# A bidirectional GRU step: transpositions in column tiles, and normalised inputs stored by token

### What does this kernel compute?

```python
def _gru_dir(x, wih, whh, bih, bhh, reverse):
    if reverse:
        x = jnp.flip(x, 1)
    gx = jnp.einsum('blc,gc->blg', x, wih) + bih
    def step(hprev, gxt):
        gh = hprev @ whh.T + bhh
        r = jax.nn.sigmoid(gxt[:, :h] + gh[:, :h])
        z = jax.nn.sigmoid(gxt[:, h:2 * h] + gh[:, h:2 * h])
        n = jnp.tanh(gxt[:, 2 * h:] + r * gh[:, 2 * h:])
        hn = (1.0 - z) * n + z * hprev
        return (hn, hn)
    _, ys = jax.lax.scan(step, h0, jnp.swapaxes(gx, 0, 1))
    out = jnp.swapaxes(ys, 0, 1)
    return jnp.flip(out, 1) if reverse else out

xn = _layernorm(x, ln_g, ln_b)
xz = jnp.einsum('bhwc,dc->bhwd', xn, w_in).reshape(B, H * W, -1)
x_inner, z = jnp.split(xz, 2, axis=-1)
# two bidirectional GRUs, one on x_inner and one on its flip: four chains of 256 steps
y = jax.nn.silu(fwd + bwd) * jax.nn.silu(z)
return x + jnp.einsum('bld,cd->blc', y, w_out).reshape(B, H, W, C)
```

### What was edited?

`x_norm_t` is stored with the tokens outside and the 16 images inside. The matmuls of the reset and update gates read their tokens from it directly, so `x_step`, its copies on GpSimd and two semaphores go. The candidate's input matmuls take 8 tokens x 16 images as one contiguous stretch. Each of the two transpositions in a step is issued as three matmuls of 32 weight columns, each to its own 32 partitions of PSUM, instead of one with 96. On VectorE two waits in front of one product change their order. The writer of `x_norm_t` ahead of the recurrence and the reader behind it use the new layout.

```diff
--- before.py
+++ after.py
@@ -140,7 +140,7 @@
         v_exp = arena[:, 0:4 * 2 * PAIRS * 2 * HD].rearrange("p (j v) -> p j v", j=4)
         mix_out = arena[:, 11536:11536 + FREQS // CORNERS * C]
         x_spat = arena[:, 11536:11536 + TILES * C].rearrange("p (t c) -> p t c", c=C)
-        x_norm_t = sb("x_norm_t", [P, IMAGES, TOK])
+        x_norm_t = sb("x_norm_t", [P, TOK, IMAGES])
 
         ident = sb("ident", [P, P])
         zeros = sb("zeros", [P, BANK])
@@ -886,7 +886,7 @@
                         for h in range(HALVES):
                             half = slice(h * P, (h + 1) * P)
                             op = act.activation(
-                                x_norm_t[0:C, i, half].rearrange("p (r w c) -> p r w c", w=2, c=WS),
+                                x_norm_t[0:C, half, i].rearrange("p (r w c) -> p r w c", w=2, c=WS),
                                 T_BANKS[(turn - 2) % 4][0:C, half].rearrange("p (w r c) -> p r w c", w=2, c=WS), ACT.Identity,
                                 bias=cols[:, GL_B:GL_B + 1], scale=cols[:, GL_G:GL_G + 1])
                         op.then_inc(placed, 1)
@@ -924,15 +924,13 @@
         stride = BANK // cols_n
         natural = "p (c b) -> p c b"
         h_t = work[:, :, 0:cols_n].rearrange("p j (c b) -> p j c b", b=IMAGES)
-        x_step = work[:, :, 64:64 + 2 * IMAGES].rearrange("p j (d b) -> p j d b", d=2)
         kept, less = (scratch[:, 512 + q * cols_n:512 + (q + 1) * cols_n].rearrange(natural, b=IMAGES) for q in range(2))
         cand = scratch[0:C, 512 + 2 * cols_n:512 + 3 * cols_n].rearrange(natural, b=IMAGES)
         reset, update, gated = (scratch[:, q * C:(q + 1) * C] for q in range(3))
         R_PS, Z_PS, N_PS = (bank[q][:, 0:C] for q in range(3))
         ZT = bank[3][0:C, 0:cols_n].rearrange(natural, b=IMAGES)
         PRE = [bank[4 + q][0:C, :].rearrange("p (t c b) -> p t c b", t=stride, b=IMAGES) for q in range(2)]
-        banks_clear, x_ready, x_used, r_done, z_done = (
-            sem("gr_banks_clear"), sem("gr_x"), sem("gr_x_used"), sem("gr_r"), sem("gr_z"))
+        banks_clear, r_done, z_done = sem("gr_banks_clear"), sem("gr_r"), sem("gr_z")
         factors_ready, update_ready, gated_ready, pre_done, cand_ready = (
             sem("gr_factors"), sem("gr_update"), sem("gr_gated"), sem("gr_pre"), sem("gr_cand"))
         zt_done, parts_ready, ht_ready, saved = (
@@ -941,35 +939,21 @@
         with nc.Block() as block:
             @block.gpsimd
             def _(pool):
-                def stage(s, j):
-
-                    pool.tensor_copy(x_step[0:C + 1, j, 0, :], x_norm_t[0:C + 1, :, bass.ds(s, 1)].rearrange("p b o -> p (b o)"))
-                    pool.tensor_copy(x_step[0:C + 1, j, 1, :], x_norm_t[0:C + 1, :, bass.ds(s * -1 + (TOK - 1), 1)].rearrange("p b o -> p (b o)"))\
-                        .then_inc(x_ready, 1)
-
-                for s in range(2):
-                    stage(s, s)
-
                 def step(s, turn, ahead):
                     odd = turn % 2
                     pool.wait_ge(ht_ready, s + 1)
                     pool.tensor_copy(hist[:, 0, :, bass.ds(s, 1), :].rearrange("p h o b -> p h (o b)"), h_t[0:C, 1 - odd, 0:2, :])
                     pool.tensor_copy(hist[:, 1, :, bass.ds(s * -1 + (TOK - 1), 1), :].rearrange("p h o b -> p h (o b)"),
                                      h_t[0:C, 1 - odd, 2:4, :]).then_inc(saved, 1)
-                    if ahead(2):
-                        pool.wait_ge(x_used, s + 1)
-                        stage(s + 2, odd)
-
                 recurrence(pool, step, turns=4)
 
             @block.tensor
             def _(pe):
-                def inputs(j, gate, out):
+                def inputs(s, gate, out):
 
                     for c in range(CHAINS):
-                        op = pe.matmul(out[32 * c:32 * c + IMAGES, :], x_step[:, j, c // 2, :],
-                                       gru_wx[:, c, gate * C:(gate + 1) * C], start=True, stop=False, skip_group_check=True)
-                    return op
+                        pe.matmul(out[32 * c:32 * c + IMAGES, :], x_norm_t[:, s if c < 2 else TOK - 1 - s, :],
+                                  gru_wx[:, c, gate * C:(gate + 1) * C], start=True, stop=False, skip_group_check=True)
 
                 def hidden(state, gate, out, start, stop):
 
@@ -981,20 +965,19 @@
                 def inputs_n(c, q, first):
 
                     forward = c < 2
-                    token = first if forward else first * -1 + (TOK - stride)
+                    token = first if forward else TOK - stride - first
                     slots = PRE[q][:, :, c, :] if forward else PRE[q][:, ::-1, c, :]
-                    pe.matmul(slots, gru_wx[:, c, 2 * C:3 * C], x_norm_t[:, :, bass.ds(token, stride)].rearrange("p b t -> p t b"),
-                              start=(c == 0), stop=False, skip_group_check=True)
-
-                def prepare(j):
-
-                    inputs(j, 0, R_PS)
-                    inputs(j, 1, Z_PS).then_inc(x_used, 1)
+                    tokens = x_norm_t[:, token:token + stride, :]
+                    pe.matmul(slots, gru_wx[:, c, 2 * C:3 * C], tokens, start=(c == 0), stop=False, skip_group_check=True)
+
+                def prepare(s):
+
+                    inputs(s, 0, R_PS)
+                    inputs(s, 1, Z_PS)
 
                 pe.wait_ge(banks_clear, 5)
                 for c in range(CHAINS):
                     inputs_n(c, 0, 0)
-                pe.wait_ge(x_ready, 1)
                 prepare(0)
                 hidden(kept, 0, R_PS, False, False)
 
@@ -1008,13 +991,18 @@
                     if 2 <= t < 2 + CHAINS and ahead(stride - t):
                         inputs_n(t - 2, 1 - turn // stride, s + (stride - t))
                     pe.wait_ge(gated_ready, s + 1)
-                    pe.matmul(PRE[turn // stride][:, t, :, :], gated, pick[:, :], start=False, stop=True,
-                              skip_group_check=True).then_inc(pre_done, 1)
+                    for quad in range(C // 32):
+                        rows_q = slice(quad * 32, (quad + 1) * 32)
+                        op = pe.matmul(PRE[turn // stride][rows_q, t, :, :], gated[:, rows_q], pick[:, :], start=False, stop=True,
+                                       skip_group_check=True)
+                    op.then_inc(pre_done, 1)
                     pe.wait_ge(update_ready, s + 1)
-                    pe.matmul(ZT, update, pick[:, :], start=True, stop=True).then_inc(zt_done, 1)
+                    for quad in range(C // 32):
+                        rows_q = slice(quad * 32, (quad + 1) * 32)
+                        op = pe.matmul(ZT[rows_q, :, :], update[:, rows_q], pick[:, :], start=True, stop=True)
+                    op.then_inc(zt_done, 1)
                     if ahead(1):
-                        pe.wait_ge(x_ready, s + 2)
-                        prepare(1 - odd)
+                        prepare(s + 1)
                         pe.wait_ge(parts_ready, 2 * s + 1)
                         hidden(kept, 0, R_PS, False, False)
 
@@ -1046,8 +1034,8 @@
                     odd = turn % 2
                     dve.wait_ge(factors_ready, 2 * (s + 1))
                     dve.tensor_tensor(gated, reset, N_PS, ALU.mult).then_inc(gated_ready, 1)
+                    dve.wait_ge(zt_done, s + 1)
                     at_least(dve, saved, s - 1)
-                    dve.wait_ge(zt_done, s + 1)
                     dve.tensor_tensor(kept[0:C, :, :], ZT, h_t[0:C, odd, :, :], ALU.mult).then_inc(parts_ready, 1)
                     dve.wait_ge(cand_ready, s + 1)
                     dve.scalar_tensor_tensor(less[0:C, :, :], ZT, -1.0, cand, ALU.add, ALU.mult).then_inc(parts_ready, 1)
@@ -1091,7 +1079,7 @@
                             for h in range(HALVES):
                                 half = slice(h * P, (h + 1) * P)
                                 op = pe.matmul(Z_BANK[odd][0:C, q * TOK + h * P:q * TOK + (h + 1) * P], gru_z[:, q, :],
-                                               x_norm_t[:, bass.ds(k, 1), half].rearrange("p o (r w c) -> p w (o r) c", w=2, c=WS),
+                                               x_norm_t[:, half, k].rearrange("p (r w c) -> p w r c", w=2, c=WS),
                                                start=True, stop=True)
                         op.then_inc(gate_done, 1)
                     if live(2):
```

### What does the profiler show before the change?

One profiled execution on the slowest core, in us unless ns is written; L12 is line 12 of the kernel. 1 busy time (PEld: TensorE's weight loads), 2 busy tenths in 40 slices (PEclk: granted clock), 3 DMA queues, 4 the chain that ended last, 5 costly groups with the idle time before them and its releaser, 6 DMA issues. The chain is left out here.

```text
span 1198.0 us, 43113 instructions
## 1 busy us (share of the span) xinstructions
PE 1063.2 (89%) x18494; PEld 792.3 (66%) x18494; DVE 628.5 (52%) x2108; ACT 485.0 (40%) x1423; POOL 408.5 (34%) x1192
## 2 busy tenths in 40 slices
PE   2999999888886988999999999999999998878898
PEld 1999867576764655666666666666666666744557
DVE  8444653599996454333333333333333333978651
ACT  0122553577774435333333333333333333535243
POOL 6000021488886221333233333332233332643420
PEclk9999999999999997999999999999999999979999
DMA  5500000000000000000000000000000000041101
GB/s 198 125 1 1 1 1 1 1 2 2 2 2 1 1 1 3 3 4 3 4 3 4 4 4 3 3 4 3 3 4 4 4 3 3 1 60 25 38 14 40
DMA packets 13468, 17.52 MB, mean 15 GB/s; under 512 B 8873, under 2 KB 11676, under 8 KB 12926
## 3 DMA queue, kind: packets, MB, share of 16 engines
q1 hardware_dynamic: 12522, 12.49, 4.4%
q10 hardware_dynamic: 756, 2.28, 0.5%
HBM read 11.42 MB, written 1.57 MB: 11 GB/s over the span
## 5 line engine op out<-in xcount | busy, mean ns | idle before, releaser
L956 POOL COPY arena<-work 96x32 f32<-96x32 f32 x256 | 53.2, 208 | 390.0 <-DVE work L1055 390.0
L1051 DVE TENSOR_TENSOR scratch<-bank,work 96x64 f32<-96x64 f32 x256 | 56.6, 221 | 192.9 <-PE bank L1014 192.9
L1029 ACT ACTIVATE scratch<-bank 128x96 f32<-128x96 f32 x256 | 64.4, 251 | 230.4 <-PE bank L977 230.4
L1048 DVE TENSOR_TENSOR scratch<-scratch,bank 128x96 f32<-128x96 f32 x256 | 65.0, 254 | 142.4 <-ACT scratch L1029 138.5
L977 PE MATMUL bank<-gru_wh,scratch 128*16 128x96 f32 x4096 | 134.8, 249 | 0.6 <-DVE scratch L1051 0.6
L970 PE MATMUL bank<-gru_wx,work 128*16 128x96 f32 x4096 | 134.7, 249 | 0.0
L977 PE MATMUL bank<-gru_wh,work 128*16 128x96 f32 x4096 | 134.4, 249 | 0.0
L1011 PEld LDWEIGHTS bank<-pick,scratch 128*96 128x96 f32 x512 | 72.0, 165 | 78.3 <-DVE scratch L1048 66.0
L1011 PE MATMUL bank<-pick,scratch 128*96 128x64 f32 x512 | 90.3, 258 | 35.7 <-DVE scratch L1048 35.7
L977 PEld LDWEIGHTS bank<-gru_wh,scratch 128*16 128x16 f32 x4096 | 75.9, 95 | 41.2 <-DVE scratch L1051 40.4
L1034 ACT ACTIVATE scratch<-bank 96x64 f32<-96x64 f32 x256 | 56.4, 220 | 104.8 <-PE bank L1011 104.8
(11 more groups left out here) (163 smaller groups left out, 2017.8 us busy)
## 6 DMA issues: line engine op xcount, KB each, us to landing
arena<-in_mix_b SPq DMA_DIRECT2D x8, 216.0 KB, 9.1
arena<-arena SPq DMA_DIRECT2D x36, 48.0 KB
arena<-in_x_nat ACTq DMA_DIRECT2D x4, 384.0 KB, 5.1
x<-in_x_win SPq DMA_DIRECT2D x1, 1536.0 KB
out_x<-x SPq DMA_DIRECT2D x8, 192.0 KB, 1.9
mix_w<-in_mix_w SPq DMA_DIRECT2D x1, 1296.0 KB, 12.4
gru_wih<-in_gru_wih SPq DMA_DIRECT2D x2, 432.0 KB
conv_k<-in_conv_k ACTq DMA_DIRECT2D x1, 672.0 KB, 8.0
```

The lines of the kernel that those rows point to most:

```text
L1029: act.activation(reset, R_PS, ACT.Sigmoid).then_inc(factors_ready, 1)
L1048: dve.tensor_tensor(gated, reset, N_PS, ALU.mult).then_inc(gated_ready, 1)
L1051: dve.tensor_tensor(kept[0:C, :, :], ZT, h_t[0:C, odd, :, :], ALU.mult).then_inc(parts_ready, 1)
```

### How long did it take before?

| what | value |
|---|---|
| median time of 3 runs | 1198.25 us (1198.08 to 1198.37) |
| the profiled execution's own time | 1199.8 us |
| span of the profiled execution | 1198.0 us |
| PE busy | 1063.2 us (89%), 18494 instructions |
| DVE, ACT, POOL busy | 628.5 (52%), 485.0 (40%), 408.5 us (34%) |
| mean granted TensorE clock | 0.981 of full speed |
| candidate's input matmuls, L986, 128 columns | x256, mean 416 ns of one |
| hidden-state matmuls, L977, 96 columns | mean 249 ns of one |
| transposition of `gated`, L1011, and of `update`, L1014 | x512 each, mean 258 and 248 ns of one |
| GpSimd's wait for the new state, L956 | 390.0 us idle before it |

### Did it help?

New time over old: 0.9614, so faster.

The kernel with the change takes 1152.24 us (median of 4 runs, 1151.52 to 1153.22) against 1198.31 us for the kernel before on the same chip: ratio 0.9614, 95% interval 0.9597 to 0.9631, so 46.1 us less.

What follows compares the result with a forecast made beforehand. The prediction took one dependent chain in the recurrence, no engine, as the bound. From 1198 us it took 15 (transpositions, net of wait order) and 8 (candidate reads), added 1 (strided access): 1176 us, range 1158 to 1195.

Steps and rivals of the forecast that it cites:

- the order of VectorE's waits: Ahead of VectorE's product of state and transposed update gate: the exchanged waits may return 20 ns per step, a cost.
- the second transposition decides: Late in each step: whatever makes TensorE's second transposition end sooner moves both inputs of the next reset gate.
- The column tiles: Both transpositions per step: loading from about 560 to 240 ns, VectorE 80 ns sooner; net of waits 0.06 x 256 = 15 us.
- contiguous reads: Candidate's input matmuls: contiguous tokens save 0.06 of the 0.07 us they add to a step, x 128 = 8 us.
- The removed GpSimd copies: GpSimd's staging copies in the recurrence are off the chain, so removing them gives 0.
- The layout's cost elsewhere: Gate matmuls behind the recurrence and the normalisation access x_norm_t with a stride: 1 us back.
- The strongest way to slower: Twelve small TensorE instructions issue-bound or serialised, wait order adds latency: 0.04 us per step net, 1208 us; slower 0.12.

### Why was the prediction wrong?

The prediction was 1176 us (1158 to 1195), 22 us faster; measured were 1152.2 us, 46 us faster. The direction was right, and so was the place: most of the gain lies between the second transposition and VectorE's product, where a sooner start moves the next reset gate. But one term of the sum had the wrong sign, and that term turned out to be the largest single part of the result.

**The step that failed: the order of VectorE's waits.** Ahead of the product of state and transposed update gate VectorE waits for two semaphores (counters that one engine raises and another waits for), one counted up by the second transposition (late) and one by GpSimd's saving of the state (early). The prediction took the exchange of the two waits as a cost of 0.02 us per step, 5 us in all. Exchanged alone in the kernel before, they made it 19.0 us faster: 1179.3 against 1198.3 us. The gap between the modelled end of the transposition and the product fell from 0.11 to 0.04 us, and every step became 0.07 us shorter. Before, the wait for the transposition was an instruction of its own ahead of the product, 21 ns long with 45 ns between it and the product; exchanged, the product carries that wait itself. The forecast term of +5 us against -19.0 us measured accounts for the whole distance between the forecast 1176 and the measured 1152; the other terms missed by about 2 us each in opposite directions, and that they cancel is luck. The trace of the kernel before had hinted at it: in the same step VectorE follows ScalarE's sigmoid by 702.67 - (702.38 + 0.25) = 0.04 us, and the tanh follows the first transposition by 703.39 - (702.98 + 0.38) = 0.03 us, but this one product comes 0.11 us after its releaser. The prediction saw that the second transposition decides and didn't ask why VectorE was slower to follow it than others are.

**The main causes in a row.** From the kernel before, each part added to the last: the exchanged waits 1198.3 to 1179.3 (-19.0), the token layout with direct reads 1179.3 to 1170.7 (-8.6), the column tiles 1170.7 to 1152.2 (-18.5). The shares hold for this order alone: put first, the tiles gave only 6.0 us. All three act on one chain: sigmoid, `gated`, two transpositions, product, next reset gate.

**The column tiles: about the sum expected, by other parts.** Forecast were 0.08 us less until VectorE in each of 256 steps, 20 us; measured are 18.5 us, when the exchanged waits and the new layout are already in. That the sum fits is in part luck: one kind of step gave more than 0.08 us, the other less. The weight loads of both transpositions fell from 0.53 to 0.32 us a step, where 0.56 to 0.24 had been forecast. In steps without candidate matmuls the tiles gave 0.11 us: the six loads of a transposition last 0.15 us together where two of 96 columns lasted 0.24, and the second transposition ends 1.02 instead of 1.14 us after the reset sigmoid. In steps with candidate matmuls they gave only 0.05 us, because those still use 96 columns and the tile loads behind them wait until 0.07 us ahead of their modelled end. This cost was in no term of the prediction. With the candidate matmuls in tiles as well it went away: 1143.4 us, and all steps took 1.94 us. The Trainium skill, "TensorEngine Tiling (Array Packing)", Key Properties, says that a change of the tiling mode drains TensorE, and that different tiles can load and multiply in parallel; the runs agree with both, by the waiting loads here and the six loads in 0.15 us.

**Tiles need all their neighbours.** With the same tiles in the kernel before and nothing else changed, the time was 1192.4 us, only 6 us less: steps with the slow, strided candidate matmuls became longer, 2.25 against 2.19 us, as the tile loads had to wait for 0.66 us of 96-column matmuls, and the late wait kept its 0.07 us. With one of the two transpositions whole again the kernel took 1195.8 or 1193.5 us, more than the 1170.7 us with both whole.

**The candidate's input matmuls: right beside whole transpositions, not in the change as made.** The forecast was that contiguous reads take away 0.06 of the 0.07 us that these matmuls add to a step, 8 us in all. With the layout added to the exchanged waits and the transpositions left whole, the kernel took 8.6 us less, what the layout costs elsewhere included; first to last reset sigmoid took 9.5 us less. Read contiguously, two records last 0.46 us instead of 0.66, and with whole transpositions they vanish from the chain (2.12 to 2.05 us in the steps that have them). In the change as made they still add 0.06 us, 2.00 against 1.94, now by the wait of the tile loads. The forecast counted 128 such steps; there are 124, which changes the term by under 0.3 us. The removed GpSimd copies were counted as zero; the steps without candidate matmuls are 2.05 us with and without them.

**The layout's cost elsewhere: 1 us or more.** Forecast was 1 us. Ahead of the recurrence ScalarE's writes of the normalised inputs took 602 instead of 494 ns each (median of 32), and the first reset sigmoid came 0.8 us later. The gate matmuls behind the recurrence read 8 neighbouring elements at a time before and read every 16th element now. Their row before and after, at their line (duration ns min/median/max, first and last start us):

```profile
L1093 PE MATMUL bank<-x_norm_t,gru_z x128: 272/273/350, 1018.0 to 1053.4; 128*96 128x128 f32 x128
```

```profile
L1081 PE MATMUL bank<-x_norm_t,gru_z x128: 376/394/409, 970.1 to 1009.2; 128*96 128x128 f32 x128
```

273 became 394 ns, and the stage, by its first and last start, 1053.4 - 1018.0 = 35.4 us became 1009.2 - 970.1 = 39.1 us. All of the span behind the last reset sigmoid grew by 1.1 us only; that part of the span differs by up to 3 us between kernels that are alike there (180.7 to 183.0 us with the old layout, 181.0 to 184.2 with the new), so what the stage costs in the end stays open between 1 and 4 us.

**The strongest way to slower** was that twelve small instructions are bound by issue or by each other, and that the exchanged waits add latency. Neither happened: the exchanged waits took latency away, and putting still more matmuls, the candidate's, into tiles made the kernel faster. Where tiles lost time it was by the change of shape and not by the number of instructions, and even with one transposition whole the kernel was not slower than before (1195.8 and 1193.5 against 1198.3 us).

### What carries over to other kernels?

For each edge of a chain that repeats hundreds of times, take the gap between the releaser's end and the start of what it releases, and compare it with gaps of the same kind: one that is 0.07 us wider is a cause to look for, for instance two waits ahead of one instruction, of which the late one should be carried by the instruction itself. Here the instruction carried the wait that was written first, so the late one belongs first; look in the built program or the trace for which one has a record of its own. When matmuls on a chain are put into column tiles, put their neighbours on TensorE into the same tiles too, and look at where the weight loads start against the end of the matmuls ahead of them. An innermost contiguous moving operand is worth the layout if it shortens the chain by more than the readers and writers that must now stride lose: here, with whole transpositions, the recurrence became 9.5 us shorter, against 1 to 4 us behind it.

### What did the runs show of the hardware?

- **A second wait.** Two waits ahead of one VectorE instruction become a semaphore instruction and the instruction. With the late wait in the first, the product came 0.11 us after the modelled end of the matmul; with the late one on the product itself, 0.04 us. In column tiles the same pair is 0.13 and 0.06 us. In the kernel before, the separate instruction takes 21 ns, and the product starts 45 ns after its end (medians); why these 45 ns pass is not settled here.
- **Change of tile shape.** Weight loads for another shape started 0.07 us ahead of the modelled end of the matmuls in flight, whichever shape came first: 32 columns behind the 96-column candidate matmuls (708.63 against 708.70 us with the tiles alone in the kernel before, 665.10 against 665.18 in the change), 96 behind 32 in the change with the transposition of `update` whole (703.52 against 703.59), 32 behind 96 in the change with the transposition of `gated` whole (703.39 against 703.46), and 16 behind 96 in the kernel before (703.46 against 703.52). By median over the steps it is 0.071 or 0.072 us in each of these, and for 96 columns behind 16 too. Loads of the same shape ran further ahead: 96 behind 96 by 0.32 us in the kernel before (700.78 against 701.10), 32 behind 16 by 0.27 us in the change with the candidate's input matmuls in tiles too (660.89 against 661.16), 16 behind 32 by 0.26 us in the change (667.20 against 667.46). Columns of 16 and 32 thus count as one shape here.
- **Loads into column tiles overlap.** In the change the six loads of a transposition, 32 columns each, took 0.15 us in all with about 0.11 us for one; in the kernel before the two of 96 took 0.24 us.
- **Stride of the moving operand.** 128 columns of fp32 took 273 ns a record when read in runs of 8 neighbouring elements (the gate matmuls behind the recurrence, before), 394 ns with a stride of 64 bytes (the same, after), and 398 ns with one of 1 KB (the candidate's input matmuls, before), all medians. The Trainium skill, "SBUF — State Buffer", Door 1: The DMA port swizzle, tells of 16-byte lines in SBUF, so that fp32 loses its full rate once a stride leaves the line; the trace agrees as far as it goes, with 64 bytes and 1 KB about equally slow.
